# Three elementwise steps of the projection part computed by GpSimd instead of VectorE, in a delta-rule attention kernel on eight cores

**Profiler page.** The page is one execution under the profiler, slowest core; times in us unless marked ns, Lnnn a source line. Parts: engine busy times, 40 slices in busy tenths (PEclk is TensorE's granted clock), DMA queues, the critical chain, the costliest instruction groups (busy, mean ns, idle before and its releaser), DMA issues.

```text
span 759.2 us, 16311 instructions; the slowest of 8 cores (756.4 to 759.9 us)
## 1 busy us (share of the span) xinstructions
PE 643.9 (85%) x6032; PEld 470.2 (62%) x6032; DVE 530.7 (70%) x1331; ACT 323.8 (43%) x976; POOL 383.0 (50%) x458
## 2 busy tenths in 40 slices
PE   4849677564879999999999999998999998999973
PEld 1424333234567787787787787786767676768653
DVE  3897989896547557667567577677586859655394
ACT  1756556571535554444444344444334343321100
POOL 7051433434364575676666676775556565641000
PEclk9998889896799999999999999999999999998996
DMA  8189695726744633532624614422403040080000
GB/s 256 49 215 281 191 298 148 236 79 210 213 135 125 196 85 112 182 111 86 222 70 127 195 33 124 153 71 86 140 1 141 2 140 1 2 289 17 1 0 7
DMA packets 57314, 95.48 MB, mean 126 GB/s; under 512 B 3570, under 2 KB 38259, under 8 KB 54804
## 3 DMA queue, kind: packets, MB, share of 16 engines
q1 hardware_dynamic: 55220, 90.78, 38.0%
q10 hardware_dynamic: 2016, 3.67, 2.8%
HBM read 65.83 MB, written 27.82 MB: 123 GB/s over the span
## 4 chain that ended last, share of the span: by engine, by line
PE 58%; DVE 9%; ACT 3%; issue 2%; DVEq 0%; ACTq 0%
PE ps L672 20%; PE ps L667 5%; PE ps L657 5%; PE ps L696 4%; PE ps L709 4%; PE ps L678 3%; PE ps L715 2%; PE ps L730 2%; PE ps L683 2%; DVE p_top L1534 2%; DVE p_zw L1540 2%; PE ps L855 2%; ACT p_cols L891 1%; PE ps L1384 1%; PE ps L808 1%
## 5 line engine op out<-in xcount | busy, mean ns | idle before, releaser
L1159 POOL TENSOR_TENSOR p_wd<-p_wd,p_rows 128x128 f32<-128x128 f32 (+2 forms) x95 | 108.1, 1138 | 76.4 <-DVE p_wd L995 76.4
L891 ACT ACTIVATE p_rows<-ps 128x256 f32<-128x256 f32 x128 | 51.6, 403 | 184.6 <-PE ps L657 184.6
L672 PE MATMUL ps<-p_wd,p_gp 128*128 128x128 f32 x672 | 112.8, 289 | 2.8 <-POOL p_wd L1159 2.8
L995 DVE TENSOR_TENSOR p_gp<-ps,p_mn 128x256 f32<-128x256 f32 x224 | 102.0, 491 | 7.1 <-PE ps L667 7.1
L193 PE MATMUL ps<-p_xT,p_w 128*128 128x512 f32 (+1 forms) x256 | 100.3, 548 | 3.9 <-DMA p_w<-wpack 3.9
L672 PEld LDWEIGHTS ps<-p_wd,p_gp 128*128 128x128 f32 x672 | 90.0, 193 | 17.6 <-issue 10.2
L193 PEld LDWEIGHTS ps<-p_xT,p_w 128*128 128x128 f32 x256 | 49.6, 205 | 57.9 <-issue 47.3
L270 DVE SCALAR_TENSOR_TENSOR p_y<-ps,p_cw,p_y 128x511 f32<-128x511 f32 (+2 forms) x144 | 79.4, 605 | 7.7 <-ACT p_y L216 7.3
L1159 POOL TENSOR_TENSOR p_state<-p_state,p_decay 128x512 f32<-128x512 f32 x60 | 76.6, 1276 | 6.3 <-DMA p_decay<-scratch_ac 6.3
L995 DVE TENSOR_TENSOR p_u<-ps,p_ru 128x128 f32<-128x128 f32 x128 | 37.2, 291 | 58.2 <-PE ps L672 56.9
L1159 POOL TENSOR_TENSOR p_ru<-p_rows 128x128 f32<-128x128 f32 x128 | 60.8, 476 | 26.5 <-ACT p_kt L891 25.6
(11 more groups left out here) (188 smaller groups left out, 1327.1 us busy)
## 6 DMA issues: line engine op xcount, KB each, us to landing
p_decay<-scratch_ac SPq DMA_DIRECT2D x15, 1024.0 KB, 7.0
p_w<-wpack SPq DMA_DIRECT2D x16, 512.0 KB, 10.1
p_ia<-scratch_ia SPq DMA_DIRECT2D x14, 512.0 KB, 5.0
p_ke<-scratch_ke SPq DMA_DIRECT2D x14, 512.0 KB, 6.2
scratch_ia<-p_ia SPq DMA_DIRECT2D x3, 2048.0 KB, 9.1
scratch_ke<-p_ke SPq DMA_DIRECT2D x3, 2048.0 KB, 11.4
p_strength<-scratch_beta ACTq DMA_DIRECT2D x14, 256.0 KB, 4.6
p_kk<-scratch_kk SPq DMA_DIRECT2D x14, 256.0 KB, 6.3
```

Source lines behind the costliest of these rows:

```text
L672: return nc.tensor.matmul(out, lhsT, rhs, start=False, stop=True, skip_group_check=True)
L891: copy = lambda o, i: nc.scalar.activation(o, i, ACT.Copy)
L995: mul = lambda o, a, b: nc.vector.tensor_tensor(o, a, b, ALU.mult)
L1159: mul = lambda o, a, b: nc.gpsimd.tensor_tensor(o, a, b, ALU.mult)
```

**Starting point.**

- median time of 3 runs: 763.62 us (763.58 to 768.21)
- the profiled execution's own time: 762.2 us
- its span on the page: 759.2 us (cores 756.4 to 759.9)
- busy over the span: PE, DVE, ACT, POOL: 643.9, 530.7, 323.8, 383.0 us
- busy in the first 220 us: PE, DVE, ACT, POOL: 150.49, 166.62, 116.99, 86.46 us
- first and last head's first tap on DVE start at: 22.48 us, 172.74 us
- first work of the second part on ACT starts at: 186.44 us

**Computes.**

```python
q = silu(dwconv_causal(x @ Wq.T, qc_w, qc_b))      # 4 taps
k = silu(dwconv_causal(x @ Wk.T, kc_w, kc_b)) * SCALE
v = silu(dwconv_causal(x @ Wv.T, vc_w, vc_b))
a = sigmoid(x @ Wa.T + ba)
beta = sigmoid(x @ Wb.T + bb)
def step(St, inp):                                  # over tokens, per head
    kt, qt, vt, at, bt = inp
    err = einsum('bhij,bhj->bhi', St, kt) - vt
    Sn = at[..., None] * St - (bt[..., None] * err)[..., None] * kt[:, :, None, :]
    return Sn, einsum('bhij,bhj->bhi', Sn, qt)
```

**Change tried.**

`decayed_keys` (scaled keys and pair products) and `inverse_decays` leave VectorE's program and become part of GpSimd's, with the same operations, shapes and waits. GpSimd's loop over groups becomes one over heads. In iteration h it computes the keys of head h - 1 first, then, in the first two heads of a group, two heads' inverse decays; the values of the group before follow in a group's first head, the chunk decays of the group before in its second, the products in its third, the output decays in its fourth.

```diff
--- before.py
+++ after.py
@@ -273,45 +273,12 @@
             else:
                 ins.then_inc(sig["conv"], 1)
 
-        def decayed_keys(h):
-            hg, hh = divmod(h, HG)
-            par = hg % 2
-            dve.wait_ge(sig["silu"], 3 * h + 1)
-            dve.wait_ge(sig["strength"][h % 2], 16 * (h // 2) + 16)
-            if hh == 0:
-                dve.wait_ge(sig["zeroed"], 4)
-                if 64 * (hg // 2 - 1) + 64 > 0:
-                    dve.wait_ge(sig["stored"][par], 64 * (hg // 2 - 1) + 64)
-            nc.vector.tensor_tensor(ke[par][:, :, 0, :, hh], kk[par][:, :, :, hh],
-                                         strength[h % 2][:, :].rearrange("p (m t) -> p m t", t=LEAF), ALU.mult).then_inc(sig["kt"], 1)
-            dve.wait_ge(sig["kt"], h + 1)
-            if h - 1 > 0:
-                dve.wait_ge(sig["g_mm"], h - 1)
-            nc.vector.tensor_tensor(pr[h % 2][:, :].rearrange("p (m t) -> p m t", m=STEPS), ke[par][:, :, 0, 0:LEAF:PAIR, hh],
-                                         kk[par][:, :, 1:LEAF:PAIR, hh], ALU.mult).then_inc(sig["pr"], 1)
-
         def partner_keys(h):
             hg, hh = divmod(h, HG)
             par = hg % 2
             dve.wait_ge(sig["g_mm"], h + 1)
             nc.vector.tensor_tensor(ke[par][:, :, 1, 0:LEAF:PAIR, hh], ke[par][:, :, 0, 1:LEAF:PAIR, hh],
                                          ps[:, GB, 0:S // 2].rearrange("p (m t) -> p m t", m=STEPS), ALU.mult).then_inc(sig["ke"], 1)
-
-        def inverse_decays(h):
-
-            hg, j = divmod(h, HG)
-            par = hg % 2
-            dve.wait_ge(sig["a_exp"], h + 1)
-            if j == 0:
-                dve.wait_ge(sig["zeroed"], 4)
-                if 64 * (hg // 2 - 1) + 64 > 0:
-                    dve.wait_ge(sig["stored"][par], 64 * (hg // 2 - 1) + 64)
-                if 3 * (hg - 2) + 3 > 0:
-                    dve.wait_ge(sig["vr"], 3 * (hg - 2) + 3)
-                if hg - 1 > 0:
-                    dve.wait_ge(sig["cio"], hg - 1)
-            nc.vector.tensor_scalar(ia[par][:, :, 0, :, j], ex[h % 2][:, :].rearrange("p (m t) -> p m t", t=LEAF),
-                                         1.0, IA_MAX, ALU.add, ALU.min).then_inc(sig["ia"], 1)
 
         def leaf_decays(hg):
             dve.wait_ge(sig["j4"], hg + 1)
@@ -336,15 +303,10 @@
                 partner_keys(h - 1)
             dve.wait_ge(sig["tap"], 6 * h + 5)
             tap(Q, h, 1)
-            if hh < 2:
-                inverse_decays(HG * hg + 2 * hh)
             dve.wait_ge(sig["tap"], 6 * h + 6)
             tap(Q, h, 0)
-            if hh < 2:
-                inverse_decays(HG * hg + 2 * hh + 1)
             if hh == 3 and hg + 1 < GROUPS:
                 leaf_decays(hg)
-            decayed_keys(h)
         partner_keys(H - 1)
         leaf_decays(GROUPS - 1)
 
@@ -352,11 +314,42 @@
         for tile in (ia[0], ke[0], ia[1], ke[1]):
             nc.gpsimd.memset(tile[:, :, :, :, :], 0.0).then_inc(sig["zeroed"], 1)
         mul = lambda o, a, b: nc.gpsimd.tensor_tensor(o, a, b, ALU.mult)
-        for hg in range(GROUPS):
+        def decayed_keys(h):
+            hg, hh = divmod(h, HG)
             par = hg % 2
-            a, v = ia[par], vr[par]
-            if hg == 0:
+            pool.wait_ge(sig["silu"], 3 * h + 1)
+            pool.wait_ge(sig["strength"][h % 2], 16 * (h // 2) + 16)
+            if hh == 0:
                 pool.wait_ge(sig["zeroed"], 4)
+                if 64 * (hg // 2 - 1) + 64 > 0:
+                    pool.wait_ge(sig["stored"][par], 64 * (hg // 2 - 1) + 64)
+            nc.gpsimd.tensor_tensor(ke[par][:, :, 0, :, hh], kk[par][:, :, :, hh],
+                                         strength[h % 2][:, :].rearrange("p (m t) -> p m t", t=LEAF), ALU.mult).then_inc(sig["kt"], 1)
+            pool.wait_ge(sig["kt"], h + 1)
+            if h - 1 > 0:
+                pool.wait_ge(sig["g_mm"], h - 1)
+            nc.gpsimd.tensor_tensor(pr[h % 2][:, :].rearrange("p (m t) -> p m t", m=STEPS), ke[par][:, :, 0, 0:LEAF:PAIR, hh],
+                                         kk[par][:, :, 1:LEAF:PAIR, hh], ALU.mult).then_inc(sig["pr"], 1)
+
+        def inverse_decays(h):
+
+            hg, j = divmod(h, HG)
+            par = hg % 2
+            pool.wait_ge(sig["a_exp"], h + 1)
+            if j == 0:
+                pool.wait_ge(sig["zeroed"], 4)
+                if 64 * (hg // 2 - 1) + 64 > 0:
+                    pool.wait_ge(sig["stored"][par], 64 * (hg // 2 - 1) + 64)
+                if 3 * (hg - 2) + 3 > 0:
+                    pool.wait_ge(sig["vr"], 3 * (hg - 2) + 3)
+                if hg - 1 > 0:
+                    pool.wait_ge(sig["cio"], hg - 1)
+            nc.gpsimd.tensor_scalar(ia[par][:, :, 0, :, j], ex[h % 2][:, :].rearrange("p (m t) -> p m t", t=LEAF),
+                                         1.0, IA_MAX, ALU.add, ALU.min).then_inc(sig["ia"], 1)
+
+        def products(hg):
+
+            a = ia[hg % 2]
             pool.wait_ge(sig["ia"], 4 * hg + 4)
             mul(a[:, :, 1, 0], a[:, :, 0, 0], a[:, :, 0, 1]).then_inc(sig["pair"], 1)
             mul(a[:, :, 1, 2], a[:, :, 0, 2], a[:, :, 0, 3]).then_inc(sig["pair"], 1)
@@ -368,19 +361,25 @@
                 pool.wait_ge(sig["vr"], 3 * (hg - 1) + 3)
             mul(j3[:, :, :], a[:, :, 1, 0], a[:, :, 0, 2]).then_inc(sig["pair"], 1)
 
-            last = a[:, STEPS - OUT // LEAF:]
+        def output_decays(hg):
+
+            last = ia[hg % 2][:, STEPS - OUT // LEAF:]
             out = cio[:, hg]
             nc.gpsimd.memset(out[:, :, 3], 1.0)
             nc.gpsimd.tensor_scalar(out[:, :, 2], last[:, :, 0, 3], 1.0, None, ALU.mult)
             nc.gpsimd.tensor_scalar(out[:, :, 1], last[:, :, 1, 2], 1.0, None, ALU.mult)
             mul(out[:, :, 0], last[:, :, 0, 1], last[:, :, 1, 2]).then_inc(sig["cio"], 1)
 
+        def values(hg):
+
+            a, v = ia[hg % 2], vr[hg % 2]
             pool.wait_ge(sig["pair"], 3 * hg + 3)
             pool.wait_ge(sig["silu"], 12 * hg + 11)
             mul(v[:, :, 1], v[:, :, 1], a[:, :, 0, 0]).then_inc(sig["vr"], 1)
             mul(v[:, :, 2], v[:, :, 2], a[:, :, 1, 0]).then_inc(sig["vr"], 1)
             mul(v[:, :, 3], v[:, :, 3], j3[:, :, :]).then_inc(sig["vr"], 1)
 
+        def chunk_decays(hg):
 
             heads = slice(HG * hg, HG * hg + HG)
             A = al[:, :, heads].rearrange("p (c l) h -> p c l h", c=CHUNKS)
@@ -391,6 +390,25 @@
                 pool.wait_ge(sig["d_step"], LEAVES * hg + l)
                 mul(D[:, :, l], D[:, :, l - 1], A[:, :, l]).then_inc(sig["d_step"], 1)
             mul(ac[:, :, heads], D[:, :, LEAVES - 2], A[:, :, LEAVES - 1]).then_inc(sig["ac"], 1)
+
+        for h in range(H):
+            hg, hh = divmod(h, HG)
+            if h >= 1:
+                decayed_keys(h - 1)
+            if hh < 2:
+                for j in two:
+                    inverse_decays(HG * hg + 2 * hh + j)
+            if hh == 0 and hg > 0:
+                values(hg - 1)
+            if hh == 1 and hg > 0:
+                chunk_decays(hg - 1)
+            if hh == 2:
+                products(hg)
+            if hh == 3:
+                output_decays(hg)
+        decayed_keys(H - 1)
+        values(GROUPS - 1)
+        chunk_decays(GROUPS - 1)
 
     def store_rest(sp):
 
```

**Predicted.** VectorE was taken to set the pace in the projection part. Savings of 5.7 us in each of two groups, 3.3 in the first and 1.7 in the last, less 0.5 and 1 to 2 for TensorE's clock, gave 749 us, range 739 to 758.

**Effect.** Change in run time: +2.4%.

The changed kernel takes 783.05 us (median of 4 runs, 782.52 to 783.44), the kernel before 763.6 us beside it. The ratio is 1.0243, with a 95% interval of 1.0215 to 1.0271: slower by about 19 us. All medians and ratios in what follows leave out the executions in which the cores of one half of the chip ran markedly longer at a lower granted clock.

What follows compares the result with a forecast made beforehand.

Steps and rivals of the forecast that it cites:

- VectorE's 48.7 us: Projection part: the change takes 21.9 + 16.5 + 10.3 = 48.7 us off VectorE, of which not all comes back.
- a loop of 7.35 us per head: Each head: VectorE's key taps, 3.4 us, then ScalarE's SiLUs and taps, 3.95 us, before VectorE's next head.
- The fourth head of a group: Third group's fourth head: forecast at 8.6 us, from taps, partner keys and the 3.3 us reciprocal.
- the place of the damage: Group's first head: values ahead of keys, TensorE held before projecting two decays; second head forecast longest, 12.3 us.
- how late the pair products come: Group's first head: pair products forecast about 10 us after its first tap, with values (3 x 1.3 us) ahead.
- The second head: Third group's second head: forecast at 12.3 us, the longest of the group's four.
- the price of the inverse decays on GpSimd: GpSimd's inverse decays: estimated at 1.4 us per head, given about 1.3 us for 512 columns.
- TensorE's clock: Whole kernel: 1 to 2 us of the saving given back for a TensorE clock that falls while it stands.
- The last group: Last group of the projection part: forecast to save 1.7 us, less 0.5 in the tail where values queue behind keys.
- VectorE busy 9.6 to 9.9 of 10 us in most stretches: Projection part: VectorE sets the pace, with TensorE waiting 41.9 us for its pair products.
- The strongest way to slower: Moved forms at twice their price on GpSimd, about 42 us per group, kernel about 772 us; slower by over 1%: 0.06.
- it has the time: GpSimd: some 28 us per group with its own work, so it fits, but not everywhere in time.

**Why the prediction was wrong.**

The forecast was 749 us, in a range of 739 to 758; the kernel took 783.05 us, 2.4% more than before instead of 2% less.

**The main cause.** The change put the pair products behind two inverse decays, and behind the values or the chunk decays, in GpSimd's one program. In a group's first two heads the pairs then come some 11 us after ScalarE's first exponential (107.83 to 119.24 us and 124.49 to 135.64 us in the third group). TensorE, in program order, stands at the key product until then (6.68 and 6.42 us in the third group) with two decays still to project. ScalarE waits for these, and GpSimd waits for ScalarE: this is the ring. It takes up 16.6 and 11.8 us in the second and third head of that group, where the kernel before took 10.0 and 8.2. Of the 19.6 us by which the span grew, 17.5 were lost in the projection part. Three runs opened this ring at one point each and left the rest of the changed kernel as it was. With values and chunk decays ahead of the inverse decays on GpSimd the kernel took 763.0 us. With the key products behind the decay projections on TensorE it took 764.7 us. With the inverse decays back on VectorE it took 756.2 us. Nor is either half slow by itself: with only the inverse decays on GpSimd the kernel took 760.5 us.

**What held.** The forecast said that VectorE's 48.7 us don't all come back, because VectorE and ScalarE form a loop of 7.35 us per head; with the inverse decays back on VectorE the third head of the third group took 7.4 us. The fourth head of a group was to take 8.6 us and takes 8.61. It also named the place of the damage: values ahead of keys in a group's first head, TensorE before the decays, the second head the long one.

**The step that failed: how late the pair products come.** The forecast put them about 10 us after the first tap of a group's first head. In the third group they were done 15.0 us after it (104.23 to 119.24 us): 3.6 us until GpSimd had the first exponential, 5.1 for two inverse decays, 3.6 for the values, 2.7 for keys and pairs. At the forecast's prices (2 x 1.4, 3 x 1.3 and 2.1 us) only 1.2 us were left for the first of these. It took 3.6: TensorE had stood 2.38 us at the key product of the head before and then began the decay at a low clock, and ScalarE waited 2.06 us for it. The second head, in which the delay falls, was to take 12.3 us and took 16.6. So the late pair products, which the forecast had on the path, cost more than VectorE's relief gave. Two terms of it were mis-sized.

**The first term: the price of the inverse decays on GpSimd.** It was taken as 1.4 us from a product of two tensors of 512 columns, 1.28 us. That row was for another operation. Adding one and capping takes 2.45 us there, 3.8 times its 0.64 us on VectorE; with the cap left out it still takes 2.03 us. Products of two tensors of the same size take 1.26 us in the changed kernel, keys and pairs 1.53 and 1.11 us instead of 1.3 and 0.8. So two inverse decays hold up the pairs by 4.98 us, not 2.8, and with them a head's keys and pairs by 2.64, not 2.1. Counted in full, as an estimate, this is 2.2 us in two places of a group and 0.5 us in three: some 6 of the 11.2 us by which the third group missed its forecast (47.5 for 36.3 us). That the instruction lies on the path is shown: with the cap left out its sixteen took 7.6 us less, and the kernel about 9 us less (773.3 us).

The Trainium skill, GPSIMD Engine Reference, section 4.1, calls one-input elementwise work on GpSimd roughly line-rate and two-input work about two times slower than on VectorE. For two inputs the rows lie at or under that: where VectorE wasn't held up it took 1.12 us for the keys and 0.63 us for the pairs, GpSimd 1.53 and 1.11, which is 1.4 and 1.8 times. The one-input form with two operations took 3.8 times as long, so there page and row differ, and the measurement decides.

**The second term: TensorE's clock.** One to two us were given for it over the whole kernel. At three places of the third group, behind stands of 2.38, 6.68 and 6.42 us, the key product takes 1.22 us instead of 0.70, and the projections 8.57 and 8.96 us for 20 records and 5.87 us for 12. Where TensorE had stood a microsecond or not at all, the same strings take 7.48 us (kernel before, at 113.45 us) and 4.04 us (changed kernel, at 96.61 us). That is (0.52 + 1.09) + (0.52 + 1.48) + (0.52 + 1.83) = 6.0 us in the third group alone. The windows of the changed kernel show a granted clock of 0.50, the 1.2 GHz level, from 118 to 121 us and from 136 to 140 us, and 1.00, the 2.4 GHz level, from 124 to 131 us:

```profile
118.00:121.00 3.00, 1.71 (x3) 0.50 0.99 282
...
124.00:131.00 7.00, 5.28 (x16) 1.00 1.01 232
...
136.00:140.00 4.00, 4.00 (x6) 0.50 0.51 124
```

(Columns: window, its length, PE busy, records, granted clock, DMA share, GB/s.) The Trainium skill, TensorE: Matmul & The Clock Gate, section "What's actually happening", describes the low clock as the engine's default state, which activity releases; the trace agrees. The low clock is hardly any part of the difference between the kernels, though. In the kernel before the same third group has two such places, and (0.52 + 1.95) + (0.52 + 2.57) = 5.6 us by the same count:

```profile
101.32 1.22 PE L174 MATMUL ps<-p_pr,p_nones 128*128 128x256 f32 x2 [7.13 <-DVE p_pr L290]
102.33 9.43 PE L193 MATMUL ps<-p_xT,p_w 128*128 128x512 f32 x20
...
113.45 7.48 PE L193 MATMUL ps<-p_xT,p_w 128*128 128x512 f32 x20
123.99 1.22 PE L174 MATMUL ps<-p_pr,p_nones 128*128 128x256 f32 x2 [3.06 <-DVE p_pr L290]
125.00 6.61 PE L193 MATMUL ps<-p_xT,p_w 128*128 128x512 f32 x12
```

Prices and clock together give some 12 us for the 11.2, so not all of both lies on the path; how the 11.2 us divide between them isn't resolved.

**The last group** was to gain 1.7 us, less 0.5 in the tail, and lost 9.1. The ring cost it as much as the third (its second and third head took 17.0 and 11.5 us), but there was less to win. Before the change its third head already took 7.35 us, and its fourth, up to the fill-in matmuls, 8.6 us against 11.3 in the third group; after the change that fourth head took 8.0.

**Two slips in the forecast's working.** It called VectorE busy 9.6 to 9.9 of 10 us in most stretches; between 30 and 180 us that holds for 7 of 15 stretches, and the other eight had 6.2 to 9.1. So VectorE set the pace in fewer places than assumed. And its heads give 42.2 - 36.3 = 5.9 us for a group, where its sum has 5.7; that changes nothing.

**The strongest way to slower** was named with all moved forms at twice their price, and 772 us. Less was enough for a still longer time, 783.05 us: one form at 1.75 times its price, the two others at 1.2 and 1.4 times, and the low clock in the ring.

**What the load said and didn't say.** GpSimd is busy 145.78 of the first 205 us of the changed kernel: as forecast, it has the time. Where it stands when TensorE needs it is another matter.

**What to carry to other kernels.**

When work moves to another engine, write down what stands ahead of each result that a third engine waits for, in program order, and add that up; the engine's busy share doesn't show it. Put blocks that nobody waits for into a stretch in which the engine waits anyway: here a swap of two blocks in GpSimd's loop gave back all of the loss. In front of a wait in TensorE's program, issue first what starts the longest way back to that wait; and take the price of an operation on an engine from a row of that same operation there.

**What the runs showed of the hardware that was not expected.**

**One-input work on GpSimd.** A tensor_scalar with two operations takes 2449 ns for 512 columns, with one 2025 ns, a tensor_tensor of 512 columns 1260 ns. The output of the tensor_scalar has its elements 16 bytes apart, that of this tensor_tensor stands in runs of four. The keys' product writes its 512 elements 16 bytes apart too and takes 1528 ns, so the spacing alone doesn't make 2025 or 2449 ns. The tensor_scalar with a denser output was not tried.

**GpSimd and VectorE in each other's way.** In the kernel before, VectorE's keys took 1.12 us where GpSimd stood still and 2.18 us while it multiplied. The first row is of a head without GpSimd's products, the second of one with them, both in the timeline of VectorE; the third is GpSimd's own.

```profile
129.18 1.12 DVE L285 TENSOR_TENSOR p_ke<-p_kk,p_strength 128x512 f32<-128x512 f32 x1
...
161.84 2.18 DVE L285 TENSOR_TENSOR p_ke<-p_kk,p_strength 128x512 f32<-128x512 f32 x1
...
161.78 3.21 POOL L354 TENSOR_TENSOR p_ia<-p_ia 128x512 f32<-128x512 f32 x2 [15.05 <-DVE p_ia L313]
```

After the change GpSimd's products within the inverse decays fell from 1.70 to 1.26 us; nothing with two inputs from SBUF was left beside them on VectorE. VectorE's taps, which read one input from PSUM, stayed at 0.74 us throughout. The Trainium skill, SBUF — State Buffer, section "SBUF: two separate sides", says that a VectorE operation with two SBUF inputs and a GpSimd operation that reads SBUF exclude each other for a whole instruction; the 2.18 us beside 1.12 agree with that.

**A shorter projection part and a lower clock behind it.** With the inverse decays back on VectorE, the cores of one execution ended between 742 and 759 us. From 200 to 300 us the window rows (PE, PEld, DVE, ACT, POOL busy, granted clock, DMA share, GB/s) are, for core 5 and for core 6:

```profile
200.00:300.00 100.00, 93.20 (x1116) 75.17 (x1116) 61.82 (x192) 48.14 (x197) 64.07 (x76) 0.98 0.48 135
```

```profile
200.00:300.00 100.00, 95.79 (x1020) 76.05 (x1020) 59.56 (x184) 47.18 (x193) 52.97 (x67) 0.84 0.37 125
```

Core 5 ended at 742.9 us and core 6 at 759.0 us. Cores 2, 3 and 7 had 0.81 to 0.86 there as well, cores 0, 1 and 4 had 1.00. In the kernel before all eight had 0.97 to 1.00. Core 5 gained 759.2 - 742.9 = 16.3 us on the profiled run of before, but the time, which is that of the slowest core, fell by 0.9% only. The 16 us between cores 5 and 6 don't all come from that stretch: core 6 reached the fill-in matmuls 6.9 us later (171.3 against 164.4 us) and lost 9.2 us behind them. With values and chunk decays ahead of the inverse decays it was cores 6 and 7 that had 0.81 and 0.78 from 200 to 300 us; they ended at 762.2 and 765.0 us, and the other six, with 0.98 to 1.00, between 748.8 and 755.3 us, all of them earlier than any core before the change (756.4 to 759.9). So for these six the swap of two blocks gave more than the loss back. Why some cores were granted less is open.
